# A fused adaLN block (attention and a mixture of experts): batches written out instead of looped, other places for the pieces of neighbouring batches, ranks by five matmuls

### Which function is being tuned?

```python
# x: (16, 512, 128) f32; 16 heads of 8; 32 experts with inner width 256
mod = (silu(c) @ wmod).reshape(16, 6, 1, -1)
sa, ca, ga, sb, cb, gb = (mod[:, n] for n in range(6))
ga = (2 * (ga >= 0) - 1) * maximum(abs(ga), 0.25)      # gb likewise
h = layernorm(x) * (1 + ca) + sa
q, k = rms_norm(proj(Wq), qn_w), rms_norm(proj(Wk), kn_w);  v = proj(Wv)   # of h
x = x + ga * (softmax(q @ k.T * 8 ** -0.5) @ v) @ Wo.T
h = layernorm(x) * (1 + cb) + sb
shared = (silu(h @ shared_gate) * (h @ shared_up)) @ shared_down
logits = h @ gate_w;  e = argmax(logits);  xs = h * sigmoid(max(logits))
routed = (silu(xs @ routed_gate[e]) * (xs @ routed_up[e])) @ routed_down[e]
x = x + gb * (shared + routed)
```

### What does the change do?

Three things are done. The loop over batches 2 to 13 is replaced by written-out batches, so all step numbers are constants. The pieces of neighbouring batches stand at other steps for TensorE and ScalarE, and VectorE's order follows: among others, the ranks' places are computed behind the third activation of the feed-forward network and not behind the second, all four evacuations and output transposes have their own steps, the fourth logit matmul stands at step 20, and the stack transposes start at step 25. The ranks take five matmuls with broadcast operands instead of fourteen.

```diff
+        A_TRANSPOSE_SLOT = 0
+        PROJECT_SLOTS = (2, 4, 6, 9)
+        KEYS_SLOTS = (20, 21)
+        STACK_SLOTS = (25, 26, 27, 29)
+        EVACUATE_SLOTS = (9, 19, 25, 33)
+        OUT_SLOTS = (11, 20, 30, 34)
+        C_TRANSPOSE_O_SLOT, C_PROJECT_SLOT, C_TRANSPOSE_H_SLOT, C_COPY_H_SLOT = 6, 8, 15, 15
+        LOGIT_SLOTS = (17, 17, 17, 20)
+        COUNT_SLOT, SIGMOID_SLOT = 21, 23
         FFN_SLOTS = (18, 20, 22, 24)
-        STACK_SLOTS = (26, 27, 28, 29)
-        LOGIT_SLOTS = (17, 18)
-        PROJECT_SLOTS = (2, 4, 6, 9)
-        KEYS_SLOTS = (20, 22)
+        DOWN_SLOTS = (27, 27, 27, 27)
...
-        def batches(eng, attend):
-
-            attend(Step(0), 0, 2, True)
-            attend(Step(1), 1, 2, False)
-            with eng.Fori(0, (NB - 4) // 2) as i:
-                attend(Step(2, 2, i), 0, 2, False)
-                attend(Step(3, 2, i), 1, 2, False)
-            attend(Step(NB - 2), 0, 1, False)
-            attend(Step(NB - 1), 1, 0, False)
+        def batches(attend):
+
+            for n in range(NB):
+                attend(Step(n), n % 2, min(2, NB - 1 - n), n == 0)
...
 # ScalarE
-                    if s in (10, 18, 26):
-                        evacuate(b, (s - 10) // 8)
+                    if s in EVACUATE_SLOTS:
+                        evacuate(b, EVACUATE_SLOTS.index(s))
...
-                        if s == 2:
+                        if s == EVACUATE_SLOTS[G - 1] - PAIRS:
                             evacuate(prev, G - 1)
...
-                        if s == 21:
+                        if s == SIGMOID_SLOT:
                             c_sigmoid(prev)
...
 # VectorE
                 if later:
                     a_copy_hT(nxt)
                     a_copy_qkv(nxt, q, 0)
+                    a_copy_qkv(nxt, q, 1)
                 if not first:
                     normalise(prev, G - 1)
+                    c_copy_oT(prev)
                 if later:
-                    a_copy_qkv(nxt, q, 1)
                     a_copy_qkv(nxt, q, 2)
                 if not first:
-                    c_copy_oT(prev)
-                if not first:
                     c_residual(prev)
-                    c_center(prev)
                 if later:
                     a_copy_qkv(nxt, q, 3)
                 if not first:
-                    c_modulate(prev)
-                normalise(b, 0)
+                    c_center(prev)
                 if later:
                     a_sum_squares(nxt)
+                if not first:
+                    c_modulate(prev)
+                if later:
                     a_inverse_rms(nxt)
                     a_normed(nxt)
                 if not first:
                     c_ffn_act(prev, 0)
+                normalise(b, 0)
+                if not first:
                     c_route(prev)
+                    c_ffn_act(prev, 1)
                 if later:
                     a_stack_queries(nxt)
-                if not first:
-                    c_ffn_act(prev, 1)
-                    c_find_place(prev)
                 normalise(b, 1)
                 if not first:
                     c_ffn_act(prev, 2)
                 if later:
                     a_stack_low(nxt)
                 if not first:
-                    c_ffn_act(prev, 3)
-                if later:
-                    a_copy_stack(nxt, q, 0)
+                    c_find_place(prev)
                 if first:
                     dve.wait_ge(x_rest, 16)
+                if not first:
+                    c_ffn_act(prev, 3)
                 if later > 1:
                     a_statistics(b.plus(2))
                 if later:
-                    a_copy_stack(nxt, q, 1)
+                    a_copy_stack(nxt, q, 0)
+                if later > 1:
+                    a_center(b.plus(2))
                 if not first:
                     c_shared(prev)
                 if later:
+                    a_copy_stack(nxt, q, 1)
                     a_copy_stack(nxt, q, 2)
-                if later > 1:
-                    a_center(b.plus(2))
-                if later:
                     a_copy_stack(nxt, q, 3)
-                normalise(b, 2)
                 if later > 1:
                     a_modulate(b.plus(2))
+                normalise(b, 2)
...
 # TensorE
-                for t in range(T):
-                    o = ps_c[:, t * E:(t + 1) * E]
-                    te.matmul(o, ones_b[:, :], counts[:, :], start=True, stop=False)
-                    for u in range(t):
-                        te.matmul(o, ones_b[:, :], onehot[:, u, :], start=False, stop=False)
-                    last = te.matmul(o, before[:, :], onehot[:, t, :], start=False, stop=True)
-                last.then_inc(c_rank, 1)
+                o = ps_c[:, 0:T * E].rearrange("p (t e) -> p t e", e=E)
+                te.matmul(o, ones_b[:, :], counts[:, :].unsqueeze(1).to_broadcast([128, T, E]), start=True, stop=False)
+                for u in range(T - 1):
+                    te.matmul(o[:, u + 1:, :], ones_b[:, :], onehot[:, u:u + 1, :].to_broadcast([128, T - 1 - u, E]),
+                              start=False, stop=False)
+                te.matmul(o, before[:, :], onehot[:, :, :], start=False, stop=True).then_inc(c_rank, 1)
...
-                    if not first and s in LOGIT_SLOTS:
-                        c_logit(prev, 2 * LOGIT_SLOTS.index(s))
...
-                        if s == 4:
+                        if s == OUT_SLOTS[G - 1] - PAIRS:
                             transpose_o(prev, G - 1)
...
-                            c_logit(prev, 2 * LOGIT_SLOTS.index(s) + 1)
+                        for t in range(T):
+                            if s == LOGIT_SLOTS[t]:
+                                c_logit(prev, t)
...
-                        if s == 27:
-                            c_downs(prev)
+                        for t in range(T):
+                            if s == DOWN_SLOTS[t]:
+                                c_downs(prev, t)
                     if later:
-                        if s == 1:
+                        if s == A_TRANSPOSE_SLOT:
                             a_transpose_h(nxt)
...
-                    if s in (12, 20, 28):
-                        transpose_o(b, (s - 12) // 8)
+                    if s in OUT_SLOTS:
+                        transpose_o(b, OUT_SLOTS.index(s))
```

More of the change, by code:

```diff
@@ L388, in attend @@
                     store_z(b.plus(-1))
-            batches(sp, attend)
+            batches(attend)
             def load_down(lo, hi):
@@ L508, in attend @@
                     a_rstd_h(b.plus(2))
-            batches(pool, attend)
+            batches(attend)
             b = Step(NB - 1)
@@ L606, in attend @@
                         prev = b.plus(-1)
-                        if s == 15:
+                        if s == C_COPY_H_SLOT:
                             c_copy_hT(prev)
-                        if s == 2:
+                        if s == EVACUATE_SLOTS[G - 1] - PAIRS:
                             evacuate(prev, G - 1)
@@ L612, in attend @@
                             c_ffn_tanh(prev, FFN_SLOTS.index(s))
-                        if s == 21:
+                        if s == SIGMOID_SLOT:
                             c_sigmoid(prev)
-            batches(act, attend)
+            batches(attend)
             b = Step(NB - 1)
@@ L888, in c_shared @@
             def c_shared(b):
-                dve.wait_ge(c_down, b.at(1, 1))
+                dve.wait_ge(c_down, b.at(T, T))
                 v.tensor_tensor(tmp_c[:, :, :], ps_c[:, :].rearrange("p (t d) -> p t d", d=D),
@@ L1009, in attend @@
                 if later:
+                    a_copy_stack(nxt, q, 1)
                     a_copy_stack(nxt, q, 2)
-                if later > 1:
-                    a_center(b.plus(2))
-                if later:
                     a_copy_stack(nxt, q, 3)
-                normalise(b, 2)
                 if later > 1:
                     a_modulate(b.plus(2))
+                normalise(b, 2)
                 if later:
                     slow_shift(nxt, q)
-            batches(dve, attend)
+            batches(attend)
             b = Step(NB - 1)
@@ L1297, in c_ffn_step, with c_downs @@
                 te.matmul(ps_a[:, N // 2:], su_sb[:, k * 128:(k + 1) * 128], tokens, start=True, stop=True).then_inc(c_ffn_ps, 1)
[L1299 to L1305, removed]
+            def c_downs(b, t):
+                if t == 0:
+                    pe.wait_ge(c_ffn, b.at(C_FFN, C_FFN))
+                    pe.wait_ge(c_place, b.at(4, 4))
+                for k in range(IK):
+                    last = te.matmul(ps_c[:, t * D:(t + 1) * D], ffn_h[:, k, t * 128:(t + 1) * 128], sd_sb[:, k, :],
+                                     start=(k == 0), stop=(k == IK - 1))
                 last.then_inc(c_down, 1)
@@ L1331, in attend @@
                     if not first:
-                        if s == 4:
+                        if s == OUT_SLOTS[G - 1] - PAIRS:
                             transpose_o(prev, G - 1)
```

(29 more changed lines are left out.)

### What does the profiler show before the change?

One profiled execution on the slowest core, in us unless ns is written; L12 is line 12 of the kernel. 1 busy time (PEld: TensorE's weight loads), 2 busy tenths in 40 slices (PEclk: granted clock), 3 DMA queues, 4 the chain that ended last, 5 costly groups with the idle time before them and its releaser, 6 DMA issues.

```text
span 1028.1 us, 21427 instructions
## 1 busy us (share of the span) xinstructions
PE 880.0 (86%) x5894; PEld 394.9 (38%) x5895; DVE 658.8 (64%) x2196; ACT 664.2 (65%) x1044; POOL 272.0 (26%) x306
## 2 busy tenths in 40 slices
PE   3789998979897989799979897999999856999993
PEld 1223333333333333233333333343343333666662
DVE  8466675837583758375837583858573453777773
ACT  1598787848785878587848785878788601344441
POOL 1000212211221122012201221112120240888886
PEclk9799999989998999899979998999999956999998
DMA  4850101010101010101010101010000365566652
GB/s 123 270 174 3 48 1 49 6 46 1 49 6 46 1 49 11 41 1 49 11 41 1 49 6 46 1 49 14 31 22 22 104 192 153 98 106 102 103 99 32
DMA packets 58150, 57.97 MB, mean 56 GB/s; under 512 B 7632, under 2 KB 49632, under 8 KB 58000
## 3 DMA queue, kind: packets, MB, share of 16 engines
q1 hardware_dynamic: 41648, 40.78, 14.1%
q0 software_dynamic: 15024, 13.94, 7.4%
q10 hardware_dynamic: 1328, 1.47, 0.5%
HBM read 34.80 MB, written 22.40 MB: 56 GB/s over the span
## 4 chain that ended last, share of the span: by engine, by line
PE 61%; DVE 16%; issue 10%; ACT 8%; DMA 2%; SPq 1%; POOL 1%; DVEq 0%; ACTq 0%; POOLq 0%
PE pv L1235 19%; PE sc L1224 9%; PE sc L1408 7%; PE ps_a L1169 6%; ACT arena L555 5%; PE ps_c L1304 3%; PE ps_a L1185 2%; PE ps_c L1257 2%; ACT oT L579 2%; DVE ffn_t L882 2%; PE pv L1415 1%; PE ps_c L1422 1%; PE pv L1243 1%; PE ps_a L1422 1%; DVE place L866 1%
## 5 line engine op out<-in xcount | busy, mean ns | idle before, releaser
L555 ACT ACTIVATE arena<-sc 128x1024 f32<-128x1024 f32 x512 | 510.4, 1029 | 161.0 <-PE sc L1224 155.0
L1235 PE MATMUL pv<-arena,vx 128*16 128x512 f32 x2048 | 278.9, 617 | 0.8 <-ACT arena L555 0.8
L1224 PE MATMUL sc<-arena 32*128 32x512 f16 x1024 | 184.5, 395 | 44.9 <-issue 25.0
L1224 PEld LDWEIGHTS sc<-arena 32*128 32x128 f16 x1024 | 45.6, 91 | 252.5 <-issue 130.7
L525 POOL DMA_INDIRECT out<-o_tok,m_id x80 | 124.4, 1555 | 49.1 <-DVE o_tok L1102 33.6
L470 POOL TENSOR_SCALAR rstd_c<-mv_c 128x4 f32<-128x4 f32 x16 | 4.0, 249 | 378.8 <-DVE mv_c L818 378.8
L1408 PE MATMUL sc<-wgu,qk_sq 128*128 x160 | 88.0, 633 | 0.0
L493 POOL DMA_INDIRECT expert_rows<-rows,place_i x64 | 65.2, 1018 | 47.3 <-DVE place_i L876 32.7
L1169 PE MATMUL ps_a<-wT,hT 128*128 128x384 f32 x122 | 60.8, 583 | 6.6 <-DVE hT L708 6.6
L637 ACT ACTIVATE qk<-sc 128x256 f32<-128x256 f32 x80 | 30.8, 384 | 53.3 <-PE sc L1408 36.5
L713 DVE TENSOR_TENSOR qk<-ps_a,wn_all 128x256 f32<-128x256 f32 x61 | 25.6, 419 | 61.4 <-ACT qk_sq L560 61.4
(11 more groups left out here) (211 smaller groups left out, 1411.9 us busy)
## 6 DMA issues: line engine op xcount, KB each, us to landing
stack<-expert_rows SPq DMA_DIRECT2D x71, 130.0 KB, 2.1
mod_c<-mod_rows SPq DMA_DIRECT2D x16, 256.0 KB, 3.6
wgu<-in_L_ffn_routed_gate_w SPq DMA_DIRECT2D x1, 4096.0 KB, 16.8
wgu<-in_L_ffn_routed_up_w SPq DMA_DIRECT2D x1, 4096.0 KB, 28.1
out<-z SPq DMA_DIRECT2D x16, 256.0 KB, 4.2
expert_rows<-pad_rows SPq DMA_DIRECT2D x16, 130.0 KB, 3.8
mod_a<-mod_rows SPq DMA_DIRECT2D x15, 128.0 KB, 3.1
hT<-expert_rows SPq DMA_DIRECT2D x10, 130.0 KB
```

The lines of the kernel that those rows point to most:

```text
L555: nc.scalar.activation(probs[s % NP], sc[s % 2][:, :], ACT.Exp, scale=c_reg).then_inc(exp_done, 1)
L1224: last = te.matmul(sc[s % 2][:, n * N:(n + 1) * N], qks[p][q, 1, g, t * 128:(t + 1) * 128], qks[p][q, 0, g, :], start=True, stop=True)
L1235: last = te.matmul(pv[g % 2][32 * j:32 * j + 16, :], vx[p][:, t, g * HG + j, :], probs[(2 * u + j // 2) % NP][:, j % 2 * N:(j % 2 + 1) * N ...
```

### What were the times without the change?

| | |
|---|---|
| median of 3 runs | 1031.1 us (1029.23 to 1032.17) |
| the profiled execution, its span | 1029.76 us, 1028.1 us |
| TensorE matmuls busy | 880.0 us (86% of the span), 5894 instructions |
| VectorE busy | 658.8 us (64%) |
| ScalarE busy | 664.2 us (65%) |
| GpSimd busy | 272.0 us (26%) |
| mean granted clock of TensorE | 0.94 |

### Faster or slower?

Change in run time: +9.7%.

The change made the kernel slower: 1131.6 us (median of four runs, 1125.4 to 1135.3) against 1030.4 us, a ratio of 1.0974 with a 95% interval of 1.0921 to 1.1028. The span of the profiled execution is 1123.4 us. This is the page of the changed kernel, its busy times and two rows of its forty slices.

The account below looks back on a forecast made before the run. TensorE was taken to set the time through the sixteen batches. Loop turns 45.5, ranks 6 and order 9 sum to 60.5 us, so 1031.1 becomes 970 us, range 952 to 990.

Parts of the forecast that it names:

- The loop: Turns of the six-pass batch loop: writing all batches out removes 25.0 us of issue waits and 20.5 us of lowered clock, 45.5 us.
- The worry that written-out code is slow to be supplied: Middle batches: long straight code could stall the instruction supply, though batches already written out show none; no size given.
- The ranks: Small matmuls of each batch: nine fewer would be 0.8 us, half counted for equal columns, 0.4 x 15 = 6 us.
- The places: TensorE's 13.1 us wait for ffn_h: computing places behind the third feed-forward activation wins 9 us of it.
- The other moves: Remaining order changes: counted as zero; the 12.8 us of waits for exponentials may grow as TensorE nears ScalarE's pace.
- The strongest way to the other side: Last logits and stack transposes: tighter steps stall TensorE 4 us a batch, 60 us, ending at 1040 us; slower overall 0.03.

### Why was the prediction wrong?

The forecast was 970 us and the kernel took 1131.6 us; it gave slower a chance of 0.03.

**The main cause.** VectorE's new order makes TensorE wait for it at three places in a batch, and the granted clock falls to half behind most of these waits. With VectorE's order of before put back in the changed kernel, everything else as changed, the time was 978.5 and 990.8 us: 141 to 153 us of the loss go with the order. In the changed kernel the waits at the three places are 24.7 us (values for the first normalisation, which now stands behind the first feed-forward activation), 31.0 us (the first stack transpose for the last activation, behind the places and the low parts of the stacks) and 43.8 us (further stack transposes for copies that stand behind statistics and behind the shared network's sum), 99.5 us together. Against the kernel with the loop written out, five matmuls and the old order and steps, all of TensorE's waits in the batches grew from about 46 to 105 us, 59 us. The spans of the two differ by 1123.4 - 985.2 = 138 us. The rest is TensorE's work at a lower clock: the same 5750 matmuls were busy 944.8 us against 861.1, 84 us more, and from 100 to 750 us the granted clock was 0.87 against 1.00.

**The half clock belongs to the waits.** In one batch TensorE waited 1.65 us for the normalisation, then worked from 436.5 to 442.9 us at 0.50, was back at 1.00, waited 2.25 us and 0.91 us ahead of the stack transposes, and worked at 0.50 from 453.5 to 460 us. With the first normalisation alone moved back, the wait of 24.7 us went, the other two stayed at 43.7 and 31.0 us, the clock rose from 0.87 to 0.94 and the time fell by 88 us (83 us between the profiled executions, 57 us of it TensorE's busy time). With the stack copies alone moved back, 36 us of waits went, the clock rose to 0.92 and the time fell by 82 us (76 us between the profiled executions, 39 us of it busy time). The Trainium skill, "TensorE: Matmul & The Clock Gate", section "HAM oscillation — how this bites in real kernels", tells of a kernel in which a wait in every tile brings the half rate back each time; this trace shows stretches at 0.50 in every batch from 100 to 740 us, with waits for VectorE in the place of waits for DMA, but not behind every single wait.

**The loop.** It was forecast that writing out the batches takes away five gaps of about 5 us and the half clock behind them, 45.5 us. With that alone the kernel took 988.6 us against 1032.6, 44.0 us less, at a clock of 1.00 from 100 to 750 us. This step was right in mechanism and close in size. In the profiled executions 25.0 us of standing still went, as forecast, and 14.6 us of TensorE's busy time (880.0 to 865.4 us), against 20.5 us forecast for the half clock. The worry that written-out code is slow to be supplied has nothing in the runs.

**The ranks.** Nine small matmuls fewer were put at 0.4 us a batch, 6 us in all. Added to the loop written out they brought 1.7 us, with overlapping intervals; busy time fell by 0.27 us a batch. Mis-sized, and small.

**The places.** Moving the places (VectorE's work on the ranks) behind the third feed-forward activation was counted as 9 us won, and this step failed by its sign. The wait it was read from did go, from 11.9 to 2.2 us, when the move was made alone in the kernel with the loop written out and five matmuls, but 17.6 us of a new wait appeared: the places now stand ahead of the fourth activation, and the first stack transpose waits for that one. The kernel took 997.5 us, 10.7 us more. A wait was credited without asking who waits for what is now pushed back.

**The other moves.** Everything else in VectorE's new order was counted as zero, and this was the step that decided the outcome: two of these moves, taken back one at a time, gave 88 and 82 us. The order was looked at for what it freed, and each moved piece was not followed to TensorE's next need of a later one. The diff and the steps give all three places: the first stack transpose, at step 25, needs the last activation, ahead of which the places now stand beside the low parts of the stacks; the ninth group of values, at step 19, needs the first normalisation, which was put behind an activation of a feed-forward step at 18; the transpose at step 27 needs a copy that was put behind the sum that itself waits for matmuls at step 27.

**The strongest way to the other side** was named as stalls by tighter steps of TensorE, 4 us a batch, ending at 1040 us. The place was half right (the stack transposes), the engine and the size were not. The new steps with VectorE's old order took 978.5 and 990.8 us, on either side of the 986.8 us with the old steps. They matter mainly with the new order: that order costs 61 us with the old steps (1047.5 us) and 141 to 153 us with the new ones. With the old steps the waits were 25.1, 20.6 and 17.7 us and the clock from 100 to 750 us 0.98; with the new ones the last two were 43.8 and 31.0 us and the clock 0.87. The price of a stall was also taken as its own length, although the same profile showed a half clock behind every gap at a loop turn.

**What stays open.** Why a wait is followed by half clock in one batch and not in another. From 100 to 740 us, the wait of about 1.7 us for the normalisation was followed by stretches at 0.50 in 11 of 12 batches of the changed kernel, and with the old steps in 8 of 13. The moves taken back singly, the first normalisation and the stack copies, add up to 170 us, more than the whole order costs, so no share can be given to each.

### What carries over to other kernels?

When the order of an engine that is not the bottleneck is changed, follow every piece that moved back to the next instruction of the bottleneck engine that needs it or its successors, step by step; its average load (58% here) says nothing on that. Price a wait of TensorE by itself and by the half clock that may follow: here a wait of about 1.65 us in each of 15 batches, 24.7 us in all, cost 88 us. To see whether half clock follows a wait, look at it in many batches: neighbouring batches of one kernel differ. Parts of a change that are good by themselves (here the loop written out, 44 us) should be measured alone, since together with a bad order they don't show.

### What was not expected of the hardware?

Waits of 1.65 to 2.25 us were enough to be followed by TensorE's granted clock at 0.50 for 3 to 6.5 us. The length of a wait doesn't settle it. In the kernel with only the places moved, a wait of up to 1.3 us in each of 14 batches left the clock at 1.00 from 100 to 750 us. With VectorE's old order and the new steps, a wait of only 0.9 us was followed, some 2.5 us later, by about 3 us at 0.50 in 11 of 14 batches. With the first normalisation early, a wait of 2.20 us ahead of the third stack transpose was followed by about 3 us at 0.50 in 7 of 13 batches and by 1.00 in the other 6. A turn of the hardware loop cost TensorE about 5 us of standing still, and 44.0 us for five turns with the half clock behind them; written out, with the steps and order of before, the sixteen batches showed neither.
